# Weight chunks' transfers on ScalarE's queue with two chunk buffers, the high parts ahead of the activations, and the other layers' weights in one copy and one load

**Profile.** One profiled execution on the slowest core, in us unless ns is written; L12 is line 12 of the kernel. 1 busy time (PEld: TensorE's weight loads), 2 busy tenths in 40 slices (PEclk: granted clock), 3 DMA queues, 4 the chain that ended last, 5 costly groups with the idle time before them and its releaser, 6 DMA issues.

```text
span 1266.4 us, 19216 instructions
## 1 busy us (share of the span) xinstructions
PE 1154.4 (91%) x6178; PEld 907.5 (72%) x6178; DVE 803.9 (63%) x1440; ACT 601.0 (47%) x994; POOL 214.6 (17%) x266
## 2 busy tenths in 40 slices
PE   4799999999985798788799999999999999999997
PEld 3577777777754687677688686886868868688785
DVE  2767777777742754454458585685856867567674
ACT  1355565646452343333255455555445554455543
POOL 1243333333322333444100000000000000000000
PEclk9999999999988798988899999999999999999999
DMA  3322222222214344444623352143421434213420
GB/s 97 99 60 79 75 74 77 68 79 70 80 48 150 117 165 150 157 141 141 224 67 130 120 167 101 50 150 116 165 83 50 149 128 154 93 40 132 133 83 34
DMA packets 71163, 135.96 MB, mean 107 GB/s; under 512 B 14272, under 2 KB 32592, under 8 KB 71120
## 3 DMA queue, kind: packets, MB, share of 16 engines
q1 hardware_dynamic: 71120, 135.46, 32.7%
HBM read 107.65 MB, written 30.41 MB: 109 GB/s over the span
## 4 chain that ended last, share of the span: by engine, by line
PE 52%; DVE 16%; issue 9%; DMA 7%; SPq 6%; ACT 5%; POOL 5%; DVEq 0%; POOLq 0%; ACTq 0%
PE bank L1467 17%; PE bank L1429 9%; ACT op_hi L733 5%; DVE op_lo L1032 4%; DMA hid_scratch<-comb 3%; PE bank L1217 3%; POOL comb L547 3%; PE bank L1198 3%; SPq L381 3%; PE bank L1275 2%; PE bank L1479 2%; DVE neg_max L857 2%; PE bank L1238 2%; PE bank L1180 2%; PE bank L1201 2%
## 5 line engine op out<-in xcount | busy, mean ns | idle before, releaser
L1467 PE MATMUL bank<-op_hi,w_ring 128*128 128x512 f32 x896 | 352.8, 394 | 13.7 <-DVE x_blk L1093 7.9
L1467 PE MATMUL bank<-op_lo,w_ring 128*128 128x512 f32 x896 | 349.1, 390 | 0.0
L1032 DVE TENSOR_TENSOR op_lo<-x_blk,op_hi 128x512 fp32r<-128x512 f32 x288 | 194.2, 686 | 120.7 <-ACT op_hi L733 120.7
L1467 PEld LDWEIGHTS bank<-op_hi,w_ring 128*128 128x128 f32 x896 | 168.1, 188 | 62.2 <-DVE x_blk L1089 13.4
L733 ACT ACTIVATE op_hi<-x_blk 128x512 fp32r<-128x512 f32 x288 | 170.7, 621 | 77.0 <-PE bank L1467 62.0
L1467 PEld LDWEIGHTS bank<-op_lo,w_ring 128*128 128x128 f32 x896 | 168.3, 188 | 34.1
L857 DVE TENSOR_REDUCE neg_max<-bank 128x2 f32<-128x512 f32 (+1 forms) x192 | 125.9, 685 | 54.6 <-PE bank L1201 53.6
L599 ACT ACTIVATE p<-bank 128x512 f32<-128x512 f32 x192 | 111.2, 598 | 70.8 <-PE bank L1217 67.3
L757 ACT ACTIVATE x_blk<-x_blk,scales 128x512 f32<-128x512 f32 x96 | 69.5, 724 | 136.5 <-DVE x_blk L1085 49.5
L1429 PE MATMUL bank<-tile_hi,ffn_w 128*128 128x512 f32 x256 | 101.5, 396 | 0.0
L1429 PE MATMUL bank<-tile_lo,ffn_w 128*128 128x512 f32 x256 | 101.5, 396 | 0.0
(11 more groups left out here) (128 smaller groups left out, 1981.3 us busy)
## 6 DMA issues: line engine op xcount, KB each, us to landing
w_ring<-hid_scratch SPq DMA_DIRECT2D x112, 512.0 KB, 4.7
hid_scratch<-comb SPq DMA_DIRECT2D x8, 1792.0 KB, 6.2
comb<-in_hid_d SPq DMA_DIRECT2D x8, 768.0 KB, 4.5
xt<-in_x_t SPq DMA_DIRECT2D x16, 256.0 KB
xtok<-in_x_tok SPq DMA_DIRECT2D x16, 256.0 KB
resid<-in_x_t SPq DMA_DIRECT2D x16, 256.0 KB, 3.1
x_scratch<-x SPq DMA_DIRECT2D x16, 256.0 KB, 2.6
tile_in<-x_scratch SPq DMA_DIRECT2D x8, 512.0 KB, 4.1
```

The source lines that it names most:

```text
L1032: nc.vector.tensor_tensor(op_lo[:, o % OP_RING, k], x_blk[:, operand_home(o), k], op_hi[:, o % OP_RING, k].bitcast(F32), ALU.subtract).the ...
L1467: last = mm(banks[first_bank + m][:, :], w, read(v[:, q % OP_RING, k, :]), start=k == 0 and v is op_hi and i not in (P2, P3), stop=k == KB ...
```

**Starting point.**

- time, median of 3 runs: 1268.65 us (1268.19 to 1270.12)
- the profiled execution's own time: 1268.22 us
- its span: 1266.4 us
- PE, matmuls busy: 1154.4 us, 91% of the span
- DVE busy: 803.9 us, 63%
- ACT busy: 601.0 us, 47%
- POOL busy: 214.6 us, 17%
- DMA traffic: 135.96 MB, mean 107 GB/s
- mean granted clock of TensorE: 0.969

**Computes.**

```python
def cond(x, lang):                       # an adapter per language, then layer norm
    h = relu(x @ W1[lang] + b1[lang]);  x = x + h @ W2[lang] + b2[lang]
    return layernorm(x) * gamma[lang] + beta[lang]
def attn(x):                             # 16 heads of 16, one key and value head, causal
    q, k, v = x @ Wq.T, x @ Wk.T, x @ Wv.T
    return softmax(mask(q k / 4)) v @ Wf.T + bf
def cond2(x, expert):                    # 256 -> 1024 -> 192 shared and 64 of an expert
    h = gelu(x @ fc1_w.T + fc1_b)
    return concat(h @ fc2_w.T + fc2_b, h @ experts_w[expert].T + experts_b[expert])
def ffn(x):                              # ternary weights and a scale per output
    h = silu(x @ w1.T * s1) * (x @ w2.T * s2)
    h = gelu(h @ h1.T * sh1);  h = gelu(h @ h2.T * sh2)      # both 1024 -> 1024
    return h @ w3.T * s3
x = x + attn(cond(x, lang))
x = x + ffn(cond2(x, expert))
```

**Patch.** SyncE loads the first two chunks, into two buffers, early in the first stage. ScalarE issues the store of each chunk when its sums are made, ahead of its own check of it, and issues the load of chunk t + 2 before the fourth activation of tile t. The ring `w_ring` is first filled after the chunks and pieces are checked as well as stored. The other weights are copied to `ffn_scratch` in one transfer and loaded in one transfer three sequences before the end of the first stage. In the last stage ScalarE issues the four high parts of an operand and then the four activations, at three places of each hidden layer. The loops over tiles on ScalarE and GpSimd are written out.

```diff
+        before_ring = ExitStack()
+        comb1 = sb("comb1", [P, 8, HALF], F32, before_ring)
+        junk = sb("junk", [P, STORED * HALF], BF16, before_ring)
+        before_ring.close()
...
-        comb = sb("comb", [P, 8, HALF], F32, one)
+        comb = [sb("comb0", [P, 8, HALF], F32, one), comb1]
...
-            def store_ffn(b):
-                cols = bass.ds(b * SHARE, SHARE)
-                sp.dma_start(ffn_scratch[:, cols], ffn_d[:, cols]).then_inc(s["ffn_copied"], 16)
-
-            def load_ffn(b):
-                cols = bass.ds(b * SHARE, SHARE)
-                sp.wait_ge(s["ffn_copied"], 16 * (b + 1))
-                settle(sp, "sp_settled")
-                sp.dma_start(ffn_w[:, cols].bitcast(F32), ffn_scratch[:, cols]).then_inc(s["ffn_loaded"], 16)
-
+            def store_ffn():
+                sp.dma_start(ffn_scratch[:, :], ffn_d).then_inc(s["ffn_copied"], 16)
+
+            def load_ffn():
+                sp.wait_ge(s["ffn_copied"], 16)
+                sp.dma_start(ffn_w[:, :].bitcast(F32), ffn_scratch[:, :]).then_inc(s["ffn_loaded"], 16)
...
-            def load_chunk(c):
-                if not is_first(c):
-                    sp.wait_ge(s["comb_stored"], 16 * c)
-                    sp.wait_ge(s["comb_checked"], c)
-                    settle(sp, "sp_settled")
-                src = hid_d[bass.ds(c, 1)].rearrange("a p s c -> p (a s) c")
-                sp.dma_start(comb[:, A11:A11 + 3, :], src[:, 0:3, :]).then_inc(s["comb_loaded"], 16)
-                sp.dma_start(comb[:, A21, :], src[:, 3, :]).then_inc(s["comb_loaded"], 16)
-
-            def store_chunk(layer, k, c):
-                sp.wait_ge(s["comb_made"], 4 * (c + 1))
-                sp.dma_start(hid_scratch[layer, :, :, bass.ds(k, 1), :].rearrange("s p a c -> p s (a c)"), comb[:, 0:STORED, :]).then_inc(s["comb_stored"], 16)
-
-            load_chunk(0)
-            store_ffn(0)
-            load_ffn(0)
+            for c in range(2):
+                sp.dma_start(comb[c][:, A11:A11 + 3, :], hid_d[c, :, 0:3, :]).then_inc(comb_loaded[c % 2], 16)
+                sp.dma_start(comb[c][:, A21, :], hid_d[c, :, 3, :]).then_inc(comb_loaded[c % 2], 16)
             move_maxima(0, 0)
             load_front(3)
-            store_ffn(1)
-            load_ffn(1)
             move_maxima(1, 1)
+            store_ffn()
             with sp.Fori(0, (B - 4) // 2) as pair:
                 for step in (1, 2):
                     b = 2 * pair + step
-                    store_ffn(b + 1)
                     load_front(b + 3)
-                    load_ffn(b + 1)
                     store_x1(b - 1)
...
             for b in range(B - 3, B + 1):
-                if b < B - 1:
-                    store_ffn(b + 1)
-                    load_ffn(b + 1)
+                if b == B - 3:
+                    load_ffn()
...
-            store_chunk(0, 0, 0)
-            load_chunk(1)
             sp.dma_start(fc2_raw[:, :, :], fc2_w).then_inc(s["fc2_loaded"], 16)
...
                     load_x(t + 1)
-                    store_chunk(layer, k, t + 1)
...
-            with sp.Fori(0, 3) as t:
-                cond2_tile(t, 0, t + 1, True)
-                load_chunk(t + 2)
-            with sp.Fori(3, TILES - 2) as t:
-                cond2_tile(t, 1, t - 3, True)
-                load_chunk(t + 2)
-            cond2_tile(TILES - 2, 1, KB - 1, True)
+            with sp.Fori(0, TILES - 1) as t:
+                cond2_tile(t, True)
...
             sp.wait_ge(s["comb_stored"], 16 * CHUNKS)
+            sp.wait_ge(s["comb_checked"], CHUNKS)
+            sp.wait_ge(s["low_step"], HEAD + W_PIECES)
...
-                pool.wait_ge(s["comb_loaded"], 32 * (c + 1))
+                pool.wait_ge(comb_loaded[c % 2], 32 * (c // 2 + 1))
+                w = comb[c % 2]
...
-            def check_chunk(c):
+            def load_chunk(c):
+                act.wait_ge(s["comb_stored"], 16 * (c - 1))
+                act.wait_ge(s["comb_checked"], c - 1)
+                act.dma_start(comb[c % 2][:, A11:A11 + 3, :], hid_d[c, :, 0:3, :]).then_inc(comb_loaded[c % 2], 16)
+                act.dma_start(comb[c % 2][:, A21, :], hid_d[c, :, 3, :]).then_inc(comb_loaded[c % 2], 16)
+
+            def finish_chunk(c):

                 act.wait_ge(s["comb_made"], 4 * (c + 1))
-                if not is_first(c):
+                layer, k = divmod(c, KB)
+                if c:
+                    act.wait_ge(s["comb_stored"], 16 * c)
+                act.dma_start(hid_scratch[layer, :, :, k, :].rearrange("s p c -> p s c"), comb[c % 2][:, 0:STORED, :]).then_inc(s["comb_stored"], 16)
+                if c:
                     act.wait_ge(s["comb_checked"], c)
+                if c > 1:
                     act.wait_ge(s["low_step"], HEAD + c - 1)
-                nc.scalar.activation(junk[:, :], low_halves(comb[:, 0:STORED, :].rearrange("p s c -> p (s c)")), ACT.Copy,
-                                     accum_out=low_sums[:, bass.ds(c, 1)]).then_inc(s["comb_checked"], 1)
+                nc.scalar.activation(junk[:, :], low_halves(comb[c % 2][:, 0:STORED, :].rearrange("p s c -> p (s c)")), ACT.Copy,
+                                     accum_out=low_sums[:, c:c + 1]).then_inc(s["comb_checked"], 1)

             def check_piece(t):
                 act.wait_ge(s["comb_checked"], t + 2)
-                nc.scalar.activation(junk[:, 0:PIECE], low_halves(ffn_w[:, bass.ds(t * PIECE, PIECE)]), ACT.Copy,
-                                     accum_out=low_sums[:, bass.ds(t + CHUNKS, 1)]).then_inc(s["low_step"], 1)
-
+                nc.scalar.activation(junk[:, 0:PIECE], low_halves(ffn_w[:, t * PIECE:(t + 1) * PIECE]), ACT.Copy,
+                                     accum_out=low_sums[:, t + CHUNKS:t + CHUNKS + 1]).then_inc(s["low_step"], 1)
+
+            finish_chunk(0)
...
-            act.wait_ge(s["ffn_loaded"], 16 * B)
-            check_chunk(0)
+            act.wait_ge(s["ffn_loaded"], 16)

             def cond2_tile(t):
                 for m in range(KH):
+                    if m == 3 and t + 2 < CHUNKS:
+                        load_chunk(t + 2)
...
-            with act.Fori(0, W_PIECES) as t:
+            for t in range(TILES):
                 cond2_tile(t)
-                check_chunk(t + 1)
-                check_piece(t)
...
                     high(pair, o + P3, m)
+                for m in range(KB):
                     act.wait_ge(s["c21_ready"], KB * run + m + 1)
                     gelu("c21", 1, m, x_blk[:, at["c21"], m], "x21_ready")
                 for m in range(KB):
                     high(pair, o + PRODUCTS, m)
+                for m in range(KB):
                     act.wait_ge(s["c22_ready"], KB * run + m + 1)
                     gelu("c22", 1, m, x_blk[:, at["c22"], m], "x22_ready")
                 for m in range(KB):
                     high(pair, o + PRODUCTS + 1, m)
+                for m in range(KB):
                     act.wait_ge(s["c12_ready"], HEAD + KB * run + m + 1)
                     gelu("c12", 0, m, x_blk[:, at["c12"], m], "x12_ready")
```

More of the change, by code:

```diff
@@ L78 @@
 UNITS = 2 * FILLS
-SHARE = FFN_COLS // B
 PIECE = FFN_COLS // W_PIECES
@@ L145, in build @@
                 unit_mm raw_ready hi_ready act_ready y_ready y_stored
-                comb_loaded comb_made comb_checked comb_stored low_step bits_max bits_summed flag_ready
+                comb_made comb_checked comb_stored low_step bits_max bits_summed flag_ready
                 yc_loaded yc_hi yc_split resid2_loaded sil_ready prod_ready in_mm h_mm w3_part out_mm
@@ L151, in build @@
             s[name] = sem(name)
+        comb_loaded = [sem(f"comb_loaded_{i}") for i in range(2)]
         w_loaded = [sem(f"w_loaded_{i}") for i in range(W_RING)]
@@ L205, in build @@
         x1 = sb("x1", [P, KD, T], F32, one)
-        comb = sb("comb", [P, 8, HALF], F32, one)
+        comb = [sb("comb0", [P, 8, HALF], F32, one), comb1]
         one.close()
         two = ExitStack()
-        junk = sb("junk", [P, STORED * HALF], BF16, two)
         fc2_raw = sb("fc2_raw", [P, KH, SHARED], F32, two)
@@ L391, in load_x, with cond2_tile @@
                 sp.dma_start(xa[:, :, :], x1_scratch[:, :, bass.ds(t * TW, TW)]).then_inc(s["xa_loaded"], 16)
-            def cond2_tile(t, layer, k, more):
+            def cond2_tile(t, more):
                 if not is_first(t):
@@ L438, in _ @@
             sp.wait_ge(s["comb_stored"], 16 * CHUNKS)
+            sp.wait_ge(s["comb_checked"], CHUNKS)
+            sp.wait_ge(s["low_step"], HEAD + W_PIECES)
             for j in range(W_RING):
                 load_w(0, j)
-            cond2_tile(TILES - 1, None, None, False)
+            cond2_tile(TILES - 1, False)
             load_y(1)
@@ L546, in combine @@
                         pool.wait_ge(s["comb_made"], 4 * c + i)
-                    nc.gpsimd.tensor_tensor(comb[:, out, :], comb[:, in0, :], comb[:, in1, :], op).then_inc(s["comb_made"], 1)
```

(20 more changed lines are left out.)

**Outcome.**

| | before | after |
|---|---|---|
| time, median of 4 runs | 1269.2 us (1268.19 to 1270.12) | 1195.76 us (1192.47 to 1197.89) |
| the profiled execution, its span | 1268.22 us, 1266.4 us | 1193.99 us, 1192.2 us |
| granted clock of TensorE, mean | 0.969 | 0.989 |

What follows compares the result with a forecast made beforehand. From the attention stage's end, TensorE was taken as never quite the only limit; the change acts on what it waits for. 1268.65 - 21 - 7 - 42 + 1 = 1199.65, said as 1199 us, range 1184 to 1224 us.

Steps and rivals of the forecast that it cites:

- The last stage: Last stage: four high parts issued ahead let VectorE run at its own speed; 10.5 us back in each of 4 pairs, 42 us.
- The tiles of the middle stage: Middle stage: expert load follows the tile's output at once, so TensorE's 22.3 us wait in 6 tiles nearly goes; 21 us gained.
- The start of the middle stage: Middle stage's start: the second layer's weight load no longer stands behind a store and the next chunk's load; 7 us gained.
- The large copy: Attention stage: other layers' weights, 3 MB in one copy and one load, share a queue with small transfers; 1 us lost.
- The last tile: Middle stage's last tile: still waits for the last chunk's store and the ring's first loads; nothing gained.
- The smaller terms: Start of the middle stage, 7 us gained, and the large copy, 1 us lost.
- the larger ones: Last stage, 42 us gained, and the tiles of the middle stage, 21 us gained.

**Why the prediction came out right, and which of its terms did not.**

Forecast were 1199 us in 1184 to 1224; 1195.8 was measured. The main cause is the order of ScalarE's work in the last stage: with four high parts and then four activations put alone into the kernel before, it took 1230.1 us where the kernel before took 1271.1 us beside it. That is 41 of the 73 us, and a pair of tiles fell from 157.1 to 146.5 us.

**The last stage, forecast 42 us, measured 40.6.** The step was that high part, low part, block and activation ran as one ping-pong between ScalarE and VectorE, slower than TensorE's products, and that four high parts in a row would break it. In the changed kernel's trace the chain there is TensorE alone, and the hidden layers' matmuls start every 0.227 us. The size came from comparing one stretch that ran without waits (128 matmuls in 29.03 us) with the whole pair (157.1 us for 640 matmuls). It was too large by 1.4 us because the first of the four pairs took only 155.7 us before and so had 9.2 us to give; the others gave 10.3 to 10.6. TensorE's busy share would not have told the size: TensorE was busy for 602.6 of 631.4 us in the last stage before, since a busy time of 0.39 us covers starts every 0.227 us, and the short gaps with it.

The Trainium skill says the same in "Trainium Kernel Development and Optimization", section "Performance Expectations": matmul busy time is a bad metric for the distance to the roofline, because matmuls are pipelined. This case agrees: in the last stage the same 2561 matmuls were busy for 602.6 us before and 586.2 us after, so the idle time before, 28.8 us, was less than the 40.6 us that the stage gained.

**The tiles of the middle stage, forecast 21 us, measured 18.7.** The step was that the expert load would follow the tile's output at once, and the wait for the expert's low part would nearly go. TensorE's wait was 22.3 us in 6 tiles and is 8.1 us in 5, so it gave 14.2 us and not 21: two expert loads, their splits and SyncE's own work between them are now what a tile waits for, every 24.1 us at the best, where 28.0 were needed before. That the stage's tiles still gained 18.7 us is in part luck, by something that the prediction did not have. From tile 0's to tile 7's expert matmuls TensorE's whole idle time fell by only 10.5 us (29.3 to 18.8), and 8.2 us more came from its busy time: the same 842 matmuls took 159.9 us in place of 168.1, at a mean granted clock of 0.97 in place of 0.92, with less waiting between them. The prediction named the second buffer and the other queue together. The runs took them apart: with one buffer and ScalarE's queue the kernel took 1197.7 us, the same within the intervals. With two buffers and all transfers in SyncE's queue it took 1205.5 us, and 1203.7 us with the first store moved behind tile 0's loads, with the tiles at 24.9 and 25.0 us against 24.6. Either frees SyncE from waiting for a store to land ahead of the expert load, which was the cost; in the tiles both together add little, but the second buffer alone leaves 7 to 10 us, most of them outside tiles 0 to 5.

**The start of the middle stage, forecast 7 us, measured 13.9: this term was mis-sized by half.** The prediction took only the time by which the load of cond2's second layer stood behind a store and the next chunk's load. It missed what followed. The load itself took 4.2 us in place of 6.8, without the next chunk's load of 1 MB beside it. VectorE then had tile 0's eight units (a high and a low part each) done before GpSimd began; in the kernel before they overlapped, and VectorE's high part took 1.50 us in place of 0.42, its low part 1.63 in place of 0.69. And TensorE waited less at a time. Its clock in the kernel before, by stretches (us, then busy us and instructions of PE, PEld, DVE, ACT and POOL, granted clock, DMA share, GB/s):

```profile
404.00:412.00 8.00, 0.07 (x1) 0.00 (x0) 1.63 (x2) 0.00 (x0) 0.00 (x0) 0.63 0.73 257
412.00:420.00 8.00, 6.14 (x14) 4.45 (x15) 7.83 (x12) 3.44 (x5) 4.47 (x4) 0.52 0.33 100
```

and in the changed kernel, where it starts the same matmuls of cond2's second layer:

```profile
400.00:406.00 6.00, 5.71 (x23) 3.61 (x21) 5.83 (x12) 2.76 (x4) 0.00 (x0) 1.00 0.64 204
```

In 8 us of almost no work the granted clock fell, to 0.63 on the mean, and over the next 8 us it was 0.52, nearly its lower level of 1.2 GHz; without that pause it stayed at 1.00, which is 2.4 GHz. With this load moved ahead of the chunk's store and load in the kernel before, and nothing else, 8.2 us were gained at tile 0's output and 4.7 us at the end. So the order of the loads accounts for part of this term. The rest goes with the chunk's other transfers: in that run tile 0's expert loads still stood behind the next chunk's load, and GpSimd had the first expert 23.9 us after the last store of the first stage, against 16.8 us in the changed kernel.

**The large copy, forecast 1 us of loss: the sign was wrong.** The step was that 3 MB in the queue would hold up the small transfers of the attention stage, the moves of the softmax maxima (`q_t<-m_t`). The first stage ended 1.7 us earlier, a difference within the scatter of traces of one and the same first stage (2 to 4 us). But with the 16 parts put back into the changed kernel it took 1205.8 us, by the ratios 9 us more, with an interval of the ratio clear of the changed kernel's; in the profiled executions the first stage ended 6.9 us later. Of these, 5.5 us stood already at the first sequence, and they fit a wait in SyncE's program: each load waits for its copy, and at the start the moves of the maxima stood behind it (issued at 48.2 us against 43.6). The one copy took 11.5 us, issued behind the moves. The 9 us were measured only beside the second chunk's early load, which probably lengthened that first wait, since in the kernel before the first maxima moved at 44.8 us; the one copy was not tried in the kernel before. About 5 us of the loss lie in the second stage and stay unexplained.

**The last tile, forecast nothing.** It held: its expert matmuls still come 26 us after the last chunk's sums (25.6 before, 26.1 after), through the store, seven loads of `w_ring` and the expert load.

The smaller terms were too small by 7 and 3 us, the larger ones too large by 1.4 and 2.3 us, and 0.7 us was lost before the last stage: 69.0 us forecast, 74.2 by the spans. So the sum came out close partly because errors cancelled, and the tiles' term partly because the clock gave what the wait did not.

**What to carry to other kernels.**

Divide the time of a repeated unit by its number of matmuls and compare with a stretch that has no waits; here what was left over, 12 us of 157, was a ping-pong of two engines, of which TensorE's idle time and listed waits showed only a part. Where one engine feeds another and then waits for it, issue all feeds of a group ahead of the first wait. A transfer queue is a program: look for a wait on a landing that stands ahead of an unrelated load, and take it away by another buffer or by another queue. Here the other queue alone did all that both did (ratio 0.9423 against 0.9419); the other buffer alone did so nearly in the tiles, and left 7 to 10 us elsewhere.

**What the runs showed of the hardware.**

- VectorE and GpSimd slow each other. While GpSimd ran its sums, VectorE's 128x512 subtraction took 1.63 us in place of 0.69 and its copy with rounding 1.50 in place of 0.42. And of GpSimd's four sums of a chunk in the kernel before, the two beside VectorE's splits took 1.70 and 2.15 us, the two after them 1.3 us each. The Trainium skill, "SBUF — State Buffer", section "SBUF: two separate sides", says that VectorE (in a 2-port mode, or with two SBUF inputs against a GpSimd instruction that reads SBUF) and GpSimd share one pair of ports, which the first comer holds for its whole instruction. The traces agree: the added 0.94 and 1.08 us are less than one of GpSimd's sums (1.26 us at the shortest).
- With two chunk buffers, moving the chunks' transfers from SyncE's to ScalarE's queue was worth 7 to 10 us by the ratios (0.9473 and 0.9498 against 0.9419), and tiles 0 to 5 passed every 24.6 us against 24.9 and 25.0. The Trainium skill, "DMA: Bandwidth & Descriptors", section "Issuing engines are not separate DMA queues", says that all issuing engines feed the same 16 DMA engines, and that another issuer saves only the sequencer's time. Of the transfers themselves this holds here: the 1.8 MB store took 6.2 us at the median from SyncE's queue and 6.7 us from ScalarE's. What a second issuer also gave is a program of its own, in which a wait for a chunk's sums holds up nothing of SyncE's.
- A copy of 3 MB from DRAM to DRAM took 11.5 us, and one of 192 KB 2.9 us at the median.
- The 48 expert matmuls took 6.04 us in tiles at full clock and up to 8.5 us where the clock had fallen after a wait. This is likely part of why tiles 0 to 5 passed every 24.6 us in the changed kernel and 25.5 with the 16 parts, where the second stage's program is the same, and 25.4 with one buffer; that was not tested.
